# A fused four-layer graph network on one core: the order of calls within each engine's stream laid out anew

**Trace summary.** One profiled execution on the slowest core, in us unless ns is written; L12 is line 12 of the kernel. 1 busy time (PEld: TensorE's weight loads), 2 busy tenths in 40 slices (PEclk: granted clock), 3 DMA queues, 4 the chain that ended last, 5 costly groups with the idle time before them and its releaser, 6 DMA issues.

```text
span 2013.5 us, 39348 instructions
## 1 busy us (share of the span) xinstructions
PE 1801.9 (89%) x14232; PEld 1722.4 (86%) x14232; DVE 1583.5 (79%) x4714; ACT 1408.0 (70%) x3123; POOL 303.8 (15%) x187
## 2 busy tenths in 40 slices
PE   2798999999999999999999999999999999998855
PEld 2698989899898988989898898989889898988845
DVE  7668878797887879788887978788787878978634
ACT  2578778686877768687776868678686867868512
POOL 2001112020211202021110201112020211202020
PEclk6799999999999999999999999999999999999967
DMA  5000000000000000000000000000000000000000
GB/s 146 11 1 12 1 22 1 22 1 1 22 2 22 1 22 1 2 22 1 22 1 22 1 2 22 1 22 1 22 1 1 22 1 22 2 12 1 1 11 11
DMA packets 22637, 26.11 MB, mean 13 GB/s; under 512 B 1072, under 2 KB 21424, under 8 KB 22320
## 3 DMA queue, kind: packets, MB, share of 16 engines
q1 hardware_dynamic: 22448, 23.60, 3.9%
HBM read 15.21 MB, written 8.39 MB: 12 GB/s over the span
## 4 chain that ended last, share of the span: by engine, by line
PE 43%; DVE 31%; ACT 13%; issue 9%; POOL 3%; DMA 0%; SPq 0%; POOLq 0%; DVEq 0%; ACTq 0%
PE bank L782 30%; DVE PT_low L1278 5%; PE bank L826 4%; DVE bn_b L1380 3%; PE bank L887 3%; DVE work L1402 3%; ACT GP L462 3%; PE bank L972 3%; ACT GP L454 3%; DVE VH_low L1302 2%; ACT PT_high L470 2%; POOL rstd_b L366 2%; DVE hT_low L1302 2%; PE bank L851 1%; DVE low_top L1259 1%
## 5 line engine op out<-in xcount | busy, mean ns | idle before, releaser
L782 PE MATMUL bank<-VH_high,PT_high 128*128 128x256 f32 x1280 | 383.1, 299 | 7.6 <-DVE PT_low L1278 6.8
L782 PE MATMUL bank<-VH_low,PT_high 128*128 128x256 f32 x1280 | 363.6, 284 | 0.0
L782 PE MATMUL bank<-VH_high,PT_low 128*128 128x256 f32 x1280 | 362.8, 283 | 0.0
L470 ACT ACTIVATE PT_high<-bank 128x512 fp32r<-128x512 f32 x448 | 269.2, 602 | 121.1 <-PE bank L826 74.9
L462 ACT ACTIVATE GP<-GP,shift 128x512 f32<-128x512 f32 x448 | 321.6, 720 | 36.3 <-DVE shift L1262 35.3
L1278 DVE TENSOR_TENSOR PT_low<-bank,PT_high 128x512 fp32r<-128x512 f32 x448 | 304.1, 682 | 30.3 <-ACT PT_high L470 29.1
L1251 DVE CUSTOM_DVE_ANT_0 GP<-bank,mask 128x512 f32<-128x512 f32 x448 | 293.0, 685 | 3.9 <-issue 2.9
L826 PE MATMUL bank<-ident,GP 128*128 128x128 f32 x1792 | 270.9, 281 | 24.1 <-ACT GP L462 23.0
L782 PEld LDWEIGHTS bank<-VH_high,PT_high 128*128 128x128 f32 x1280 | 249.2, 195 | 20.0 <-DVE PT_low L1278 14.9
L887 PE MATMUL bank<-ident,work 128*128 128x128 f32 x1152 | 174.6, 290 | 84.8 <-DVE work L1402 62.6
L782 PEld LDWEIGHTS bank<-VH_low,PT_high 128*128 128x128 f32 x1280 | 248.8, 194 | 0.6
(11 more groups left out here) (160 smaller groups left out, 4899.1 us busy)
## 6 DMA issues: line engine op xcount, KB each, us to landing
work<-in_x SPq DMA_DIRECT2D x16, 512.0 KB, 4.9
out_x<-work SPq DMA_DIRECT2D x16, 512.0 KB, 3.2
work<-in_adj SPq DMA_DIRECT2D x1, 1024.0 KB, 5.7
GP<-in_L_gnn_W_heads SPq DMA_DIRECT2D x2, 512.0 KB, 7.2
work<-in_L_gnn_a_heads SPq DMA_DIRECT2D x1, 1024.0 KB, 9.6
GP<-in_L_gnn_W_out SPq DMA_DIRECT2D x1, 1024.0 KB, 11.6
work<-in_L_gnn_W SPq DMA_DIRECT2D x1, 512.0 KB, 12.3
work<-in_L_gnn_w SPq DMA_DIRECT2D x2, 256.0 KB, 9.2
```

What stands on the lines that cost most here:

```text
L470: act.activation(PT[0][:, i % T_RING, :, :], T_bank[i % T_RING][:, :] .rearrange("p (j n) -> p j n", n=P), ACT.Copy).then_inc(high_done, 1)
L782: mm = pe.matmul(dst, left(a), right(b), start=first and m == 0, stop=last and m == 2)
```

**Starting point.**

- time, median of 3 runs: 2016.95 us (2015.89 to 2017.45)
- the profiled execution's own time: 2015.3 us
- its span in the profile: 2013.5 us
- busy TensorE (matmul): 1801.9 us, 89%
- busy VectorE: 1583.5 us, 79%
- busy ScalarE: 1408.0 us, 70%
- busy GpSimd: 303.8 us, 15%
- chain that ended last, by engine: TensorE 43%, VectorE 31%, ScalarE 13%, issue 9%

**Task.**

```python
def gat(x, W, a, alpha):                 # one attention head
    Wh = x @ W
    e = leaky_relu(Wh @ a_own [:, None] + Wh @ a_neighbour [None, :], alpha)
    return softmax(where(adj > 0, e, -1e9)) @ Wh

def L1(x):                               # four heads, an output head, a feed-forward net
    h = concat([elu(gat(x, W_heads[k], a_heads[k], 0.01)) for k in range(4)])
    out = elu(gat(h, W_out, a_out, 0.01))
    y = relu(out @ w1 + b1) @ w2 + b2 + out
    return layernorm(y) * gamma + beta

x = layernorm(x + concat(gat(x, W0, a0, 0.2), x @ W0))            # L0
x = layernorm(x + L1(x))
x = layernorm(x + deg * (x @ Wi.T + b) + adj @ (x @ Wj.T))        # L2
x = layernorm(x + gat(x, W3, a3, 0.2))                            # L3
```

**Patch.** The lists of calls in the bodies of TensorE, ScalarE and VectorE are put into another order, and the tables of steps (`PE_A`, `ACT_A`, `DVE_A`), which turn a step into a semaphore count and into one of the two A banks, follow them. No operation, buffer or wait is added or taken away. The core of the diff, in order: the table of VectorE, the head of TensorE's body, TensorE around the second layer's transposes, and two stretches of VectorE's body. ScalarE's body and the rest of the others are permuted in the same manner.

```diff
@@ -101,10 +101,10 @@
     ("x3T", 0), ("x3T", 1), ("V3", 0), ("V3", 1), ("V3", 2), ("V3", 3))
 DVE_A = in_turn(
     "A", ("x1T", 0), ("x1T", 1), ("V0H", 0), ("V0H", 1), ("V0H", 2), "fH", ("V0H", 3), ("V1H", 0), ("V1H", 1),
-    "h0", ("V2H", 0), ("T0H", 0), ("T0H", 1), ("V2H", 1), "h1", ("V3H", 0), ("V3H", 1), ("x0T", 0), ("T1H", 0),
-    ("x0T", 1), ("T1H", 1), ("x0sum", 0), ("V0", 0), "f0", ("x0sum", 1), ("V0", 1), "h2", ("T2H", 0), ("T2H", 1),
-    "h3", ("T3H", 0), ("T3H", 1), ("VO", 0), ("VO", 1), "ln0_stats", ("VO", 2), "ln0_aggr", "fO", ("VO", 3),
-    "ln0_var", "ln0_out")
+    "h0", ("V2H", 0), ("T0H", 0), ("T0H", 1), ("V2H", 1), "h1", ("V3H", 0), ("V3H", 1), ("T1H", 0), ("x0T", 0),
+    ("x0T", 1), ("T1H", 1), ("x0sum", 0), "f0", ("V0", 0), "h2", ("x0sum", 1), ("T2H", 0), ("V0", 1), ("T2H", 1),
+    "h3", ("T3H", 0), ("T3H", 1), ("VO", 0), ("VO", 1), "ln0_stats", "ln0_aggr", "ln0_var", ("VO", 2), "fO",
+    "ln0_out", ("VO", 3))
 DVE_B = in_turn(
     "B", "h1b", ("outT", 0), ("outT", 1), ("ffn1", 0), ("ffn1", 1), ("ffn2", 0), ("ffn2", 1), "ln1_stats",
...
@@ -986,18 +979,18 @@
                 a, b, pre = k in A_KINDS, k in B_KINDS, k in PRE_KINDS
                 if b:
                     turn("O1", n - 1, 0)
+                    turn("O1", n - 1, 1)
                 if a:
                     x1_turn(n, 0)
                     x1_turn(n, 1)
                 if b:
-                    turn("O1", n - 1, 1)
                     weighted("O1", n - 1, 0)
                     turn("O1", n - 1, 2)
-                    turn("O1", n - 1, 3)
                 if a:
                     v_head(n, 0, 0)
                     v_head(n, 0, 1)
                 if b:
+                    turn("O1", n - 1, 3)
                     weighted("O1", n - 1, 1)
                 if a:
...
@@ -1056,24 +1049,24 @@
                     v_head(n, 3, 0)
                     v_head(n, 3, 1)
                     turn("H2", n, 1)
-                    turn("H2", n, 2)
+                    weighted("H2", n, 0)
+                    t_head(n, 1, 0)
                 if pre and k != "pre":
                     x0_turn(n, 0)
                 if a:
-                    weighted("H2", n, 0)
+                    turn("H2", n, 2)
                 if b:
                     x2_turn(n, 0)
                 if a:
-                    t_head(n, 1, 0)
+                    turn("H2", n, 3)
                 if pre and k != "pre":
                     x0_turn(n, 1)
                 if a:
+                    t_head(n, 1, 1)
...
+                    elu(n, 1)
                 if b:
                     norm_var("ln1o", n)
                 if a:
-                    elu(n, 1)
                     tile_a(n, "V3H", 0, VH[1])
+                    tile_a(n, "V3H", 1, VH[1])
                 if b:
                     norm_out("ln1o", n, xb, xb)
                 if a:
-                    tile_a(n, "V3H", 1, VH[1])
+                    low("H2", n, 1)
+                    t_head(n, 1, 0)
                 if pre and k != "pre":
                     tile_a(n, "x0T", 0, xTa)
-                if a:
-                    low("H2", n, 1)
-                    mask_max("H3", n, 2)
                 if b:
                     tile_b(n, "x2T", 0, xTb)
                 if a:
-                    t_head(n, 1, 0)
+                    inverses("H2", n)
                 if pre and k != "pre":
                     tile_a(n, "x0T", 1, xTa)
                 if a:
+                    t_head(n, 1, 1)
+                if b:
+                    tile_b(n, "x2T", 1, xTb)
+                if a:
+                    mask_max("H3", n, 2)
+                if b:
+                    own_message(n, 0)
+                if a:
+                    low("H2", n, 2)
+                if pre:
+                    first_sum(n, 0)
+                if a:
                     mask_max("H3", n, 3)
-                if b:
-                    tile_b(n, "x2T", 1, xTb)
-                if a:
-                    inverses("H2", n)
+                if pre:
+                    row_scalars(n, "L0", 0)
+                if a:
                     shifts("H3", n)
-                    t_head(n, 1, 1)
-                    low("H2", n, 2)
-                if pre:
...
+                    norm_stats("ln0", n, x0)
+                if b:
+                    row_tile_low_b(n, 3)
+                if pre:
+                    norm_aggr("ln0", n)
+                    norm_var("ln0", n)
                 if a:
                     row_scalars(n, "O1", 2)
-                if b:
-                    shifts("L3", n)
-                if pre:
-                    norm_stats("ln0", n, x0)
-                if b:
-                    row_tile_low_b(n, 3)
-                if a:
                     row_tile_low(n, "VO", 2, VH[1], 0)
-                if pre:
-                    norm_aggr("ln0", n)
-                if a:
                     row_scalars(n, "O1", 3)
                 if b:
                     low("L3", n, 0)
                 if a:
-                    row_tile_low(n, "VO", 3, VH[1], 0)
+                    mask_max("O1", n, 0)
                 if b:
                     low("L3", n, 1)
                 if a:
-                    mask_max("O1", n, 0)
                     mask_max("O1", n, 1)
                 if b:
                     inverses("L3", n)
+                if a:
+                    mask_max("O1", n, 2)
+                if b:
                     evacuate("L3", n, 0)
                     low("L3", n, 2)
                 if a:
-                    mask_max("O1", n, 2)
+                    mask_max("O1", n, 3)
                 if b:
                     evacuate("L3", n, 1)
                     low("L3", n, 3)
-                if a:
-                    mask_max("O1", n, 3)
-                if pre:
-                    norm_var("ln0", n)
+                if pre:
+                    norm_out("ln0", n, x0, x1)
                 if b:
                     evacuate("L3", n, 2)
+                    evacuate("L3", n, 3)
                 if a:
                     shifts("O1", n)
                 if b:
-                    evacuate("L3", n, 3)
                     norm_stats("ln3", n, xb)
                     norm_aggr("ln3", n)
                     norm_var("ln3", n)
-                if pre:
-                    norm_out("ln0", n, x0, x1)
+                if a:
+                    row_tile_low(n, "VO", 3, VH[1], 0)
                 if b:
                     norm_out("ln3", n, xb, eb)
```

More of the change, by code:

```diff
@@ L589, in body @@
                 if a:
-                    exp("H0", n, 2)
-                    exp("H0", n, 3)
+                    high("H0", n, 1)
                     leaky("H1", n, 0)
                     v_head(n, 1, 0)
-                    high("H0", n, 2)
+                    exp("H0", n, 3)
+                    leaky("H1", n, 1)
                 if b:
@@ L597, in body @@
                 if a:
-                    v_head(n, 1, 1)
+                    high("H0", n, 2)
+                    leaky("H1", n, 2)
                     elu_parts("H0", n, 0)
+                    exp("H1", n, 0)
                     high("H0", n, 3)
-                    leaky("H1", n, 1)
                 if b:
@@ L605, in body @@
                     elu_parts("H0", n, 1)
-                    exp("H1", n, 0)
+                    v_head(n, 1, 1)
+                    exp("H1", n, 1)
                     elu_parts("H0", n, 2)
-                    exp("H1", n, 1)
+                    high("H1", n, 0)
                     elu_parts("H0", n, 3)
-                    leaky("H1", n, 2)
-                    high("H1", n, 0)
-                    high("H1", n, 1)
                     leaky("H1", n, 3)
                     exp("H1", n, 2)
+                    high("H1", n, 1)
+                    v_head(n, 2, 0)
+                    leaky("H2", n, 0)
                     exp("H1", n, 3)
-                    leaky("H2", n, 0)
-                    v_head(n, 2, 0)
+                    exp("H2", n, 0)
                     t_head(n, 0, 0)
                     high("H1", n, 2)
+                    t_head(n, 0, 1)
+                    elu_parts("H1", n, 0)
+                    elu_parts("H1", n, 1)
+                    high("H1", n, 3)
                     leaky("H2", n, 1)
[L621 to L625, removed]
                     v_head(n, 2, 1)
                     leaky("H2", n, 2)
+                    exp("H2", n, 1)
+                    leaky("H2", n, 3)
                     elu_parts("H1", n, 2)
@@ L669, in body @@
                 if a:
+                    high("H2", n, 3)
+                if b:
+                    tile_b(n, "mj", 0, VB[0])
+                if a:
+                    exp("H3", n, 0)
+                    leaky("H3", n, 2)
+                    exp("H3", n, 1)
                     elu_parts("H2", n, 2)
-                    high("H3", n, 0)
                 if b:
@@ L674, in body @@
                 if a:
+                    high("H3", n, 0)
```

(138 more changed lines are left out.)

106 lines of the change are left out of this document (37 added, 69 removed), and 4 rows, old and new, of tables (ACT_A, PE_A).

**Outcome.** Faster: a run takes 2.8% less time than it did.

The kernel after takes 1959.4 us (median of 4 runs, 1959.29 to 1959.79) against 2016.86 us for the kernel before (also of 4 runs): a ratio of 0.9719, with a 95% interval of 0.9704 to 0.9733, so 57 us or 2.8% faster. The profiled execution took 1959.36 us, its span is 1957.6 us.

The account below looks back on a forecast made before the run. The prediction took TensorE to set the pace inside the loop, its waits being what reordering can win. Winning 1.9 and 0.7, 2.6 us a body, gives 36 us over 14 bodies: 2017 - 36 is 1981 us, range 1950 to 2022.

Parts of the forecast that it names:

- wait of 1.9 us: First layer's projection, second half: TensorE waits for VectorE's split of head 1's second tile; all 1.9 us a body counted won.
- wait of 2.7 us at the head of a body: Transpose of x1 waits for ln0_out, which the new list writes earlier; 0.7 of the 2.7 us counted as won.
- the prediction's own counter-argument: Head of a body: late O1 shifts and VO split cost TensorE net 1.5 us a body, 2039 us; slower: chance 0.22.
- the netting: Head of a body: earlier ln0_out set against later O1 shifts and VO split, leaving 0.7 of 2.7 us won.
- predicted 2.6 us a body: Loop body: the whole 1.9 us and 0.7 of the 2.7 us of TensorE's waits won; 36 us over 14 bodies.

**Why the prediction was right in sign and range, and where its terms were wrong.**

**The main cause.** The loop over the samples, 14 bodies, became 57.3 us shorter (1637.24 to 1579.96), and three terms make up the sum. TensorE's waits (all over 0.05 us) fell from 92.4 to 65.5 us: 26.9 us, about what the wait of 1.9 us a body for VectorE's split of head 1's second tile makes (14 x 1.9 = 26.6); the kernel before with one call of GpSimd moved, which removed that wait alone, waited 65.9 us. Stretches in which TensorE was granted 1.2 instead of 2.4 GHz fell from 18 (61.4 us) to 2 (6.8 us); at 1.4 us each, read from bodies of one kernel that differ only in them (115.5 us without, 116.9 with one, 118.3 with one twice as long), that is 16 x 1.4 = 22 us. Nearly all of the other 8 us is what a wait costs beyond its idle time, about 0.16 us, since products that overlap back to back do not overlap across a wait (at the wait of 1.92 us the next product started 2.08 us late): there are 87 waits instead of 138, and by the starts of TensorE's products this extra fell from 21.8 to 14.3 us.

**The wait of 1.9 us, counted as fully won: right in size, incomplete in its reason.** The prediction said that the split stood behind the shifts of H3. Two instructions on four elements a partition would not cost 1.9 us; in every body before they took 1.0 and 2.3 us instead of 0.16 us, because two additions of GpSimd, 2.4 us each, ran at the time, and both ended with them. Moving only GpSimd's second addition away, VectorE's order untouched, made the shift 0.16 us again, removed the wait and brought the kernel from 2015.4 to 1975.95 us, ratio 0.9806; moving only the shifts gave 1989.3 us, since ScalarE then stood for the later shift and TensorE waited 1.1 us at another place. The Trainium skill, "SBUF — State Buffer", section Terms, says that VectorE and GpSimd share a port pair under an exclusive lock, held for the full instruction. The trace agrees: the instructions with two operands in SBUF ended with GpSimd's, while a split with one operand in PSUM, in the middle of GpSimd's first addition, took its usual 0.68 us (at 915.30).

**The wait of 2.7 us at the head of a body, of which 0.7 was counted as won: wrong.** Nothing was won. TensorE's waits there went from 0.62 + 2.67 to 1.75 + 1.90 us, because the shifts of O1 and the low part of the first O1 tile came later, as the prediction's own counter-argument said; the step that failed is the netting, which should have come out at 3.29 - 3.65 = -0.36 us. Changing only the head of the body made the kernel 0.28% slower (2020.8 us against 2015.4), and added to the moved shifts it changed nothing (1989.7 us against 1989.3).

**The term that was left out: the clock.** The prediction priced a wait by its length alone, though every body before shows a granted clock of 0.97 to 0.99. Filling both long waits with dummy transposes, with no order changed, no wait on another engine removed and 34 transposes a body added, kept the clock at 1.00 and made the kernel 17.5 us faster (1997.9 us against 2015.4). The Trainium skill, "TensorE: Matmul & The Clock Gate", Terms, puts the penalty at the throttled time times the share of pulses withheld; by it the 54.6 us less would be an estimate of 27 us. The 22 us worked out from bodies above decide, and the time won back can be less: with both waits filled the 14 bodies became 20 us shorter for 61.4 us of half rate, because part of a slowed stretch fell where TensorE would have waited 0.5 us anyway.

**So 1981 us was forecast and 1959 came.** The predicted 2.6 us a body was 1.9 + 0.7; the measured 57.3 / 14 = 4.1 us is 1.9 of waits, 1.6 of clock and 0.5 of overlap that fewer waits broke. The head of the body gave nothing, and what stood in place of its 0.7 us is the clock. That the time fell inside the range is in part luck: the term that was right gives 27 of the 57 us, and two that the prediction did not have give the rest.

**What stays open.** Which of two equal waits is followed by half rate (1.2 GHz): the same 1.75 + 1.90 us at the head are followed by it in 2 of 14 bodies of the kernel after, 1 of 14 with the head alone changed, and 10 of 14 with the head and the shifts changed, each counted in one execution. Why the whole order escapes it is not shown, and no single change or pair that was run wins more than 39 of the 57 us. So the clock's 22 us belong to the whole order and not to one call: with the shifts moved and one more wait of 1.1 us removed, half rate rose from 41.0 to 71.7 us and the time fell by only 4 us (1989.3 to 1985.6).

**What to carry to other kernels.**

A VectorE instruction that is far longer than its twins may be held and not late in its queue: look at what GpSimd does until the same microsecond, and move either of the two. A wait of TensorE costs its length and perhaps a stretch at half clock behind it, so read the granted clock body by body before pricing it; and since such stretches move from one wait to the next, removing one of two waits may win less than its length; here filling one won nothing and filling both won 17.5 us.

**What the runs showed of the hardware.**

Adding work made the kernel faster: 34 dummy transposes in every body, all in time in which TensorE stood still, took 0.84% off the time. And waits of 1.9 to 2.7 us, about 2% of a body, were followed by half rate again and again, while the same kernel with its waits filled ran 14 bodies at 2.4 GHz throughout. Last, two VectorE instructions of four elements a partition took 1.0 and 2.3 us instead of 0.16 while GpSimd added arrays of 128 x 1024, and ended with it.
